# The softmax denominators of the second attention: two key blocks added on GpSimd, one sum over the keys on TensorE

## Time and profile before

| | |
|---|---|
| Time before, median of 3 runs | 10158.1 us (10137.52 to 10159.14) |
| The profiled execution: its time, its span | 10147.81 us, 10146.1 us |
| PE busy | 7614.2 us (75%) |
| DVE busy | 6829.5 us (67%) |
| ACT busy | 4582.0 us (45%) |
| POOL busy | 3071.3 us (30%) |
| values times `pr` (L1195), ones times `pr` (L1197) | 2304 matmul instructions each, over 8 images |
| mean granted clock of TensorE | 0.866 |

### The profile page before, as it was taken

The page is one execution under the profiler, slowest core; times in us unless marked ns, Lnnn a source line. Parts: engine busy times, 40 slices in busy tenths (PEclk is TensorE's granted clock), DMA queues, the critical chain, the costliest instruction groups (busy, mean ns, idle before and its releaser), DMA issues. The chain is left out here.

```text
span 10146.1 us, 119518 instructions
## 1 busy us (share of the span) xinstructions
PE 7614.2 (75%) x42302; PEld 3675.8 (36%) x42302; DVE 6829.5 (67%) x12758; ACT 4582.0 (45%) x7390; POOL 3071.3 (30%) x2099
## 2 busy tenths in 40 slices
PE   5777778697777967777786977779677777869574
PEld 2352235323353233523353223532345233532353
DVE  5867686685866777676866858667775768668213
ACT  3534554354543635335543545336454355435321
POOL 4610173102810046101631028100551017310342
PEclk9987899788987989878997889879898789977797
DMA  2010000100001000100001000100001000010125
GB/s 87 1 48 1 13 17 1 48 1 20 10 23 26 1 29 1 48 1 15 15 1 48 1 26 1 32 16 1 23 1 48 1 11 10 1 48 1 29 58 181
DMA packets 144438, 239.38 MB, mean 24 GB/s; under 512 B 38340, under 2 KB 109807, under 8 KB 137297
## 3 DMA queue, kind: packets, MB, share of 16 engines
q1 hardware_dynamic: 108752, 198.01, 6.8%
q0 software_dynamic: 16512, 24.07, 0.8%
q10 hardware_dynamic: 18560, 9.44, 0.3%
HBM read 135.42 MB, written 122.68 MB: 25 GB/s over the span
## 5 line engine op out<-in xcount | busy, mean ns | idle before, releaser
L1723 DVE TENSOR_REDUCE l_attention_mx<-bank 128x1 f32<-128x512 f32 (+3 forms) x2880 | 1750.5, 658 | 522.0 <-PE bank L1570 256.4
L1666 ACT ACTIVATE l_attention_pr<-bank 128x1024 f32<-128x1024 f32 (+3 forms) x1856 | 1403.4, 798 | 940.0 <-PE bank L1587 932.4
L715 POOL TENSOR_TENSOR l_scan_hc<-l_scan_state,l_scan_cbc 128x960 f32<-128x960 f32 (+1 forms) x640 | 1357.1, 2137 | 142.6 <-DVE l_scan_state L692 136.6
L1570 PE MATMUL bank<-l_attention_K,l_attention_Q 48*128 48x512 f16 (+3 forms) x3200 | 1101.6, 409 | 77.8 <-DVE l_attention_mx L1723 58.3
L623 PE MATMUL bank<-l_scan_hc,cf 128*128 128x480 f32 (+1 forms) x2560 | 1138.4, 564 | 16.5 <-POOL l_scan_hc L715 16.5
L692 DVE TENSOR_TENSOR_SCAN l_scan_state<-bank,l_scan_end,l_scan_u 128x480 f32<-128x480 f32 (+1 forms) x1024 | 1120.1, 1148 | 7.2 <-ACT bank L660 7.2
L1689 POOL TENSOR_SCALAR_AFFINE_SELECT l_attention_pr<-l_attention_pr 128x256 f32<-128x256 f32 x576 | 232.9, 409 | 2614.9 <-ACT l_attention_pr L1666 2610.5
L1587 PE MATMUL bank<-l_attention_Q,l_attention_K 51*128 51x512 f16 (+3 forms) x3712 | 801.0, 350 | 63.3 <-DMA l_attention_Q<-l_attention_rows 35.7
L1601 PE MATMUL bank<-l_attention_pr,l_attention_V 128*32 128x512 f32 (+3 forms) x7424 | 834.8, 525 | 0.0
L639 ACT ACTIVATE l_scan_cbc<-bank 128x480 f32<-128x480 f32 (+1 forms) x640 | 355.4, 555 | 817.1 <-POOL l_scan_hc L715 622.2
L953 PEld LDWEIGHTS bank<-l_attention_V,l_attention_pr 128*128 128x128 f32 x5184 | 691.0, 194 | 54.6 <-ACT l_attention_pr L991 3.2
(11 more groups left out here) (348 smaller groups left out, 12559.4 us busy)
## 6 DMA issues: line engine op xcount, KB each, us to landing
dram_parts<-l_attention_hl SPq DMA_DIRECT2D x64, 576.0 KB, 10.7
l_attention_Q<-dram_parts SPq DMA_DIRECT2D x48, 576.0 KB, 7.2
l_attention_K<-dram_parts SPq DMA_DIRECT2D x48, 576.0 KB, 7.9
dram_y<-dram_zero SPq DMA_DIRECT2D x16, 1152.0 KB, 8.5
l_combine_y<-dram_y SPq DMA_DIRECT2D x8, 2304.0 KB, 17.9
dram_buf<-A SPq DMA_DIRECT2D x10, 1188.0 KB, 13.9
l_expert_xe<-dram_buf SPq DMA_DIRECT2D x48, 247.5 KB, 3.1
X<-in_x SPq DMA_DIRECT2D x16, 576.0 KB, 8.1
```

The lines of the kernel that those rows point to most:

```text
L715: nc.gpsimd.tensor_tensor(hc[:, s % LAG, :, 0:w], state[:, s % LONG, :, 0:w], mid(cbc[:, s % RING, 0:w], NH2), ALU.mult).then_inc(z.hc_rdy, 1)
L1570: ins = nc.tensor.matmul(bank[:, b, a * n * P:(a + 1) * n * P], Q[at:at + ROWS, r, j * P:(j + 1) * P], K[at:at + ROWS, r, m0 * P:(m0 + n) ...
L1666: nc.scalar.activation(pr[:, at:at + 2, c0:c0 + w], bank[:, 2 * (e % 2):2 * (e % 2) + 2, c0:c0 + w], ACT.Exp).then_inc(z.p_rdy, 1)
L1723: nc.vector.tensor_reduce(mx[:, units[u][0], h0:h0 + 2 * nh - 1:2, j, m0 // GN], bank[:, first_bank((what, x)), 0:nh * n * P].rearrange("p ...
```

```diff
--- before.py
+++ after.py
@@ -1061,7 +1061,7 @@
     G = H2 // GL
     with ExitStack() as ctx, stage(
             nc, "link ve lnv rstd a2_rdy z_rdy tr_ps tr_sb qk_ps v_sb hl_rdy stored loaded v_ps v_rdy ones id_rdy s_ps mx "
-                "parts rt_ps rt_sb rows st_ps p_rdy pv den rden on_rdy o_ps x_rdy x_out h_rdy") as (block, z):
+                "parts rt_ps rt_sb rows st_ps p_rdy pv both d_ps den rden on_rdy o_ps x_rdy x_out h_rdy") as (block, z):
         t = tiles(nc, ctx, "l2_attention_")
         st, mv, tmp, rstd = t("st", [P, NT, 6]), t("mv", [P, NT, 2]), t("tmp", [P, NT]), t("rstd", [P, NT])
         SPREAD = 16
@@ -1072,7 +1072,8 @@
         Q, K = t("Q2", [ROWS + 3, H2, T], F16), t("K2", [ROWS + 3, H2, T], F16)
         V = t("V2", [P, NT, DI])
         mx, nmp, rows = t("mx", [P, G, GL * NT]), t("nmp", [P, 2, 3, GL * NT], F16), t("rows", [GL * NT, 3, P], F16)
-        pr = t("pr", [P, 2, GL, WIN])
+        pr = t("pr", [P, 4, GL, WIN])
+        both = [x.rearrange("p (h n) -> p h n", h=GL) for x in (A2[:].rearrange("p j c -> p (j c)")[:, 0:GL * WIN], zT[:, 0:GL * WIN])]
         rd = t("rd", [P, 2, WIN])
         ident16 = t("ident16", [P, P], F16)
         jobs = [(g, w, i) for g in range(G) for w in range(2) for i in range(len(GROUPS))]
@@ -1148,6 +1149,13 @@
             pe.wait_ge(z.v_rdy, NT // 2)
             pe.wait_ge(z.v_sb, len(jobs))
             pe.wait_ge(z.id_rdy, 1)
+            def denominators(i):
+                pe.wait_ge(z.both, i + 1)
+                for h in range(GL):
+                    ins = nc.tensor.matmul(bank[32 * h:32 * h + 32, 4 + i % 2, WIN:2 * WIN], k.cst("ones"), both[i % 2][:, h, :],
+                                           start=False, stop=True, skip_group_check=True)
+                ins.then_inc(z.d_ps, 1)
+
             sent = turned = 0
             for what, q in events():
                 if what == "piece":
@@ -1192,11 +1200,12 @@
 
                         for h in range(GL):
                             o = bank[32 * h:32 * h + 32, 4 + i % 2, :]
-                            nc.tensor.matmul(o[:, 0:WIN], V[:, 2 * w + a, (g * GL + h) * K2:(g * GL + h + 1) * K2],
-                                             pr[:, (q - 1) % 2, h, :], start=a == 0, stop=a == 1, skip_group_check=True)
-                            ins = nc.tensor.matmul(o[:, WIN:2 * WIN], k.cst("ones"), pr[:, (q - 1) % 2, h, :],
-                                                   start=False, stop=a == 1, skip_group_check=True)
+                            ins = nc.tensor.matmul(o[:, 0:WIN], V[:, 2 * w + a, (g * GL + h) * K2:(g * GL + h + 1) * K2],
+                                                   pr[:, (q - 1) % 4, h, :], start=a == 0, stop=a == 1, skip_group_check=True)
                         ins.then_inc(z.pv, 1)
+                    if q >= 3 and q % 2:
+                        denominators((q - 3) // 2)
+            denominators(len(wins) - 1)
             pe.wait_ge(z.on_rdy, len(wins))
             for i, (j0, n) in enumerate(GROUPS):
                 if i >= 2:
@@ -1221,6 +1230,14 @@
                     act.wait_ge(z.hl_rdy, q - 2)
                 nc.scalar.activation(vf[:, q % 3, 0:n], bank[:, 2 + q % 2, 0:n], ACT.Identity,
                                      bias=(k.c_bq2, k.c_bk2)[w][:, g:g + 1], scale=(K2 ** -0.5, 1.0)[w]).then_inc(z.v_sb, 1)
+            def reciprocals(i):
+                act.wait_ge(z.d_ps, i + 1)
+                if i >= 2:
+                    act.wait_ge(z.on_rdy, i - 1)
+                nc.scalar.activation(rd[:, i % 2, :], bank[:, 4 + i % 2, WIN:2 * WIN], ACT.Ln).then_inc(z.den, 1)
+                act.wait_ge(z.den, i + 1)
+                nc.scalar.activation(rd[:, i % 2, :], rd[:, i % 2, :], ACT.Exp, scale=-1.0).then_inc(z.rden, 1)
+
             for what, q in events():
                 if what == "turn":
                     act.wait_ge(z.rt_ps, q + 1)
@@ -1229,21 +1246,16 @@
                     nc.scalar.activation(rows[:], bank[0:GL * NT, 6, 0:192].bitcast(F16).rearrange("p (a n) -> p a n", a=3),
                                          ACT.Copy).then_inc(z.rt_sb, 1)
                 elif what == "step":
+                    if q >= 4 and q % 2 == 0:
+                        reciprocals(q // 2 - 2)
                     if q < NS:
                         act.wait_ge(z.st_ps, q + 1)
-                        if q >= 2:
-                            act.wait_ge(z.pv, q - 1)
-                        nc.scalar.activation(pr[:, q % 2].rearrange("p (b h) n -> p b (h n)", b=2), bank[:, 2 * (q % 2):2 * (q % 2) + 2, :],
+                        if q >= 4:
+                            act.wait_ge(z.pv, q - 3)
+                            act.wait_ge(z.both, q // 2 - 1)
+                        nc.scalar.activation(pr[:, q % 4].rearrange("p (b h) n -> p b (h n)", b=2), bank[:, 2 * (q % 2):2 * (q % 2) + 2, :],
                                              ACT.Exp).then_inc(z.p_rdy, 1)
-                    if q >= 2 and q % 2 == 0:
-                        i = q // 2 - 1
-                        act.wait_ge(z.pv, 2 * (i + 1))
-                        if i >= 2:
-                            act.wait_ge(z.on_rdy, i - 1)
-
-                        nc.scalar.activation(rd[:, i % 2, :], bank[:, 4 + i % 2, WIN:2 * WIN], ACT.Ln).then_inc(z.den, 1)
-                        act.wait_ge(z.den, i + 1)
-                        nc.scalar.activation(rd[:, i % 2, :], rd[:, i % 2, :], ACT.Exp, scale=-1.0).then_inc(z.rden, 1)
+            reciprocals(len(wins) - 1)
 
         @block.gpsimd
         def _(pool):
@@ -1254,6 +1266,15 @@
             nc.gpsimd.tensor_tensor(k.X[:], k.X[:], A2[:], ALU.add).then_inc(z.x_rdy, 1)
             pool.wait_ge(z.x_rdy, 1)
             nc.gpsimd.tensor_tensor(k.X[:], k.X[:], mid(k.b_o2[:], NT), ALU.add).then_inc(z.x_rdy, 1)
+            pool.wait_ge(z.x_rdy, 2)
+            pool.wait_ge(z.qk_ps, len(jobs))
+            pool.wait_ge(z.v_ps, NT // 2)
+            for i in range(len(wins)):
+                pool.wait_ge(z.p_rdy, 2 * i + 2)
+                if i >= 2:
+                    pool.wait_ge(z.d_ps, i - 1)
+                at = 2 * i % 4
+                nc.gpsimd.tensor_tensor(both[i % 2], pr[:, at], pr[:, at + 1], ALU.add).then_inc(z.both, 1)
 
         @block.vector
         def _(dve):
@@ -1309,8 +1330,9 @@
                     if q >= 2:
                         dve.wait_ge(z.rt_ps, q - 1)
                     max_rows(nc, link, mx[:, q], nmp[:, q % 2], z.parts)
-                elif what == "step" and q >= 3 and q % 2:
-                    output((q - 3) // 2)
+                elif what == "step" and q >= 5 and q % 2:
+                    output((q - 5) // 2)
+            output(len(wins) - 2)
             output(len(wins) - 1)
             dve.wait_ge(z.x_rdy, 2)
             add_groups(nc, dve, k, 6, z.o_ps, z.x_out)
```

## The result

| | before | after |
|---|---|---|
| Median of 7 runs | 10148.97 us (10137.52 to 10161.01) | 10192.7 us (10179.55 to 10205.66) |
| Ratio, 95% interval | | 1.0044 (1.0032 to 1.0055) |
| Profiled execution: span | 10146.1 us | 10190.7 us |

The kernel became slower by 44 us. The page after, the engines' row: TensorE is busy for less time, GpSimd for 336 us more.

The account below looks back on a forecast made before the run. PE was taken to pace the loop in both head groups. Per image 3.1 + 0.8 - 1.9 = 2.0 us saved, 16 us for eight, gave a forecast of 10141 us, range 10114 to 10166.

Parts of the forecast that it names:

- 8 sets of ones fall away: First head group, ahead of step 16: dropping one set of ones in two, 0.51 us each, saves 4.1 us an image.
- less 1.0 us for the reductions: First head group: even steps become short enough that the pieces wait for DVE's reductions, giving back 1.0 us.
- a new loop of 3.04 us a window against 3.13: Second group: 0.50 us to the ones, 0.73 to the Ln, 0.79 for Ln and Exp, 1.02 for the next exp.
- not 0.8: Second group: the new loop lets only 0.09 us a window come back, 0.8 us an image.
- the estimated 2.28: Second group: POOL's addition of 1024 elements, scaled from 2137 ns for 960, just fits into 2.5 us.
- 1.9 us later: End of the image: the last addition stands bare, so the Ln starts after 0.1 + 2.28 + 0.05 + 0.73 us.
- a tail risk: Second group: POOL's addition beside DVE's work takes 3.2 us, paces windows at 3.45 us; 10180 us; chance of slower 0.13.

## Why the prediction was wrong

The forecast was 10141 us, a gain of 2.0 us an image (16 us off the 10158.1 us that it started from make 10142); the kernel took 10192.7 us and was slower than before, ratio 1.0044 (1.0032 to 1.0055). Times of steps below are from the start of one exp to the start of another, as a mean of the 8 images.

**The main cause: a wait that the prediction never looked at.** The change moves VectorE's output of a window by two steps, and that output frees the PSUM bank into which TensorE writes the window after next. There are two such banks. Before, the output stood in the odd step two steps ahead of the one that needs the bank. After, it stands in the very step that needs it, behind that step's two or three reductions of maxima. So in the odd steps of the first head group TensorE finishes the scores and then idles 1.14 us (two reductions) or 0.78 us (three) until the output is done. Two runs show it from both sides. With the late output alone, put into the kernel before, the time rose to 10204.27 us, ratio 1.0074 (1.0046 to 1.0102). With the output one step earlier in the changed kernel, which alters nothing else, the time was 10118.37 us, ratio 0.9994 (0.9984 to 1.0004): about 50 us came back, more than the whole loss of 44. That kernel was still no faster than the one before; what was left to lose is in the held cast and at the end, below.

**First group: "8 sets of ones fall away, 4.1 us, less 1.0 us for the reductions, so 3.1 us saved".** This is the step that failed. Steps 1 to 14 grew from 29.52 to 31.99 us an image. The arithmetic itself was good: with the output out of the way the same steps took 26.35 us, 3.2 us less than before. The prediction does not speak of the output at all, and so puts its move at nothing: it asked what waits for the reductions, and not what waits for the output behind them.

**Second group: "a new loop of 3.04 us a window against 3.13", from a window's first exp by way of the ones, the Ln and the Exp to the next window's first exp.** The loop is right and 2.94 us was measured; Ln and Exp hold the next exp back by 0.74 us and not 0.79, and the Ln starts 0.69 us after the ones and not 0.73: 0.50 + 0.69 + 0.74 + 1.01 = 2.94. From the group's first exp to its last it came to 2.2 us an image and not 0.8: mostly 0.19 us in each of 8 windows and, once, the last window's second exp, which starts 0.9 us earlier behind its first (0.9 us and not 1.82). GpSimd's addition took 2.36 us and not the estimated 2.28. The addition still fitted, with 0.27 us of waiting for it in front of the ones' weights. The estimate misread its row: line L715 is a multiplication, and its 2137 ns are a mean over two shapes. The groups of the kernel before with the shapes apart:

```profile
L715 POOL TENSOR_TENSOR l_scan_hc<-l_scan_state,l_scan_cbc 128x960 f32<-128x960 f32 x512 | 1127.4, 2218 | 111.4 <-DVE l_scan_state L692 106.8 <-ACT l_scan_cbc L639 2.2
L715 POOL TENSOR_TENSOR l_scan_hc<-l_scan_state,l_scan_cbc 128x768 f32<-128x768 f32 x128 | 230.0, 1810 | 31.2 <-DVE l_scan_state L692 29.8
```

For 960 elements it is 2218 ns, which for 1024 gives 2.37 us, what the addition took.

**The end: "1.9 us later".** Measured from the last exp to the first w_o matmul: 5.55 us against 3.59, so 1.96. What the prediction left out is what follows an idle TensorE: with the granted clock down to half rate for part of them, the 72 w_o matmuls (with the output weights) take 9.66 us and not 8.03 in most images. With the last window computed in the old way they took 8.03 us again and the kernel 10114.37 us, ratio 0.9972 (0.996 to 0.9985). The Trainium skill, "TensorE: Matmul & The Clock Gate", in Part 1 on the HAM clock gate, says that the throttled half rate is the default and that activity releases it; the trace agrees, with 0.62 behind the idle end. The idle end is neither needed for it nor always enough. In the three kernels that end on the bare addition, 21 of 24 images had slow w_o matmuls; in the four that don't, 4 of 32 had, three of them with the late output alone. What decides in those stays open.

**Contention, named only as a tail risk.** The prediction thought of an addition slowed by VectorE. It was the other way round: every addition took 2.34 to 2.37 us, also beside VectorE's work, and one VectorE cast an image took 2.22 us and not 0.20, because it came 0.20 us behind an addition and ended with it. With unread additions alone in the kernel before, steps 14 to 16 grew from 5.36 to 7.78 us an image and the kernel took 10167.91 us, ratio 1.0035 (1.002 to 1.0049). So the additions are a second cause, smaller than the late output, whose kernel had 1.0074. The Trainium skill, "SBUF — State Buffer", section "SBUF: two separate sides", says that GpSimd and a VectorE operation in a 2-port mode share a port pair under an exclusive lock, so the one that comes later waits out the whole instruction; the trace agrees, 2.22 us against 0.20. The reductions, which read PSUM, kept their 1.29 us for two beside the additions.

**What adds up.** In the profiles the stage is 63.9 us longer after the change. Per image that is 2.5 us in steps 1 to 14 and 4.0 us in steps 14 to 18 (late output, held cast and the half clock behind TensorE's 4.04 us of idling), 2.2 us won back in the second group, and 2.0 and 1.6 us lost at the end. The rest of the span is 19 us shorter in the one profile after; it is the same code, and between seven profiles it varied by 37 us, much of it in the causal attention, where the time follows the granted clock. So a few tens of microseconds of this program's time aren't owned by any line of the stage. With the output one step earlier and one addition an image held back until the casts were done, the cast took 0.20 us again and its steps 2.2 us less an image, yet that kernel took 10142.45 us, 24 us more than without the holding back. Inside the stage most of the gain was lost again where the granted clock now fell to half, at the start of the second group and for 6.9 us and not 3.4 at the end; why the causal attention ran at a lower clock is not settled.

## What to carry to other kernels

When a consumer is moved to a later step, list every buffer that it frees, and find in which step, and behind which other work of the same engine, the freeing now stands; with two buffers a delay of one round left no slack here. A cheap instruction placed behind long ones of the same engine costs its waiter the long ones. Work handed to GpSimd should be placed in time against VectorE's short SBUF-to-SBUF instructions, and not left to stand bare where TensorE has nothing to do until it ends. And a price read from a line of the page that says "+1 forms" is a mean over shapes; take it by shape before scaling it.

## What the runs showed of the hardware

- A cast of 128 x 72 from fp32 to fp16 in SBUF took 2.22 us beside a GpSimd addition of 2.36 us that had started 0.20 us earlier, and 0.20 us without; two reductions out of PSUM took 1.29 us beside such an addition as without.
- On GpSimd a product of two fp32 tensors in the scan took 1.81 us for 128 x 768 elements and 2.22 us for 128 x 960, and the sum of two took 2.36 us for 128 x 1024.
- With TensorE idle but for 0.64 us of 3.7 us, the granted clock fell to half rate early in the next work, and 72 matmuls took 9.66 us and not 8.03; so in seven of eight images, once with 10.61 us, while one had 8.03. Behind 4.04 us of idling, eight matmuls took 1.08 us and not 0.64.
- The same causal attention took 376 us in one image at a mean granted clock of 0.88 and 388 us at 0.85 in another kernel whose edits lie in an earlier stage.
